# Turning x and the output in a low-rank mixer and LSTM kernel: VectorE's block transposes in place of TensorE's

## The chip, the cores and the metric

One core of a Trainium2 chip runs the whole program. The metric is the device time of one execution in microseconds (us); for the kernel before it is given as the median of three runs, beside one execution that was profiled.

## What is computed

x is (8, 1024, 512): 8 sequences (b), 1024 tokens (t), 512 features (d). Two layers, each added to its own input, with weights that partly come from a conditioning vector of each sequence:

```
c = layernorm(cond) * gamma + beta;  w = gelu(c @ W1 + bias1) @ W2 + bias2
a1, b1, a2, b2 = split(w) as (8, 512, 8)              # rank 8, one set per sequence
mid = gelu(x @ base_down + (x @ a2) @ b2^T)           # layer 0, per token
x   = 2x + mid @ base_up^T + (mid @ b1) @ a1^T        # x + (x + out)
z_t = x_t @ Wx + b + h_(t-1) @ Wh                     # layer 1, LSTM over 1024 steps
i, f, o = sigmoid(z_i, z_f, z_o);  g = tanh(z_g)
c_t = f * c_(t-1) + i * g;  h_t = o * tanh(c_t);  h_0 = cond
out = x + h
```

All in float32. The recurrence is strictly serial: step t + 1 needs h of step t.

## The kernel before

**Blocks.** The 1024 tokens are 32 blocks (`NBLK`) of 32 tokens (`TB`), all 8 sequences together, so a block is 256 columns (`TOK`) of features on partitions. A prologue computes the weights, and runs the mixer for blocks 0 and 1 and the projection for block 0. Then a loop of 16 iterations runs two blocks each (`nc.Fori(0, NBLK // 2)` on TensorE, ScalarE and VectorE, each with its own back edge). SP and GpSimd loop once per block.

**A step.** In step s of block n (s = 0 to 31) TensorE issues, in this order: its share of the projection of block n + 1 (`project`, L744), its share of the mixer of block n + 2 (`mix`), in some steps one y turn, in even steps the injection of xz into the z banks (`inject`, L774), and then the recurrence matmuls h @ Wh of this step (`recur`, L762; h and Wh each as two float16 parts), which wait for h of the step before (`h_ok`). VectorE then turns z from PSUM (L913 `to_lanes`), sums the parts (L918), ScalarE takes the tanh (L850), and the two engines alternate down to h (L941 to L954), for two halves of the features. GpSimd copies h into `hs` (L651 `keep_h`); VectorE waits for the copy of two steps before (`hs_ok`).

**The mixer by steps.** Step 0 and 1 turn x (L685), step 3 has the first low-rank product (L693, `UM_AT`), step 17 the second (L717, `VM_AT`); the terms of `mid` (L705, L710) and of the output (L727, L732) fill the other steps, one in even and two in odd ones (`spread`). Steps 0 and 1 have no term. VectorE takes the products in steps 4 and 18 (L896, L900) and writes the mixer's result `x2s` in steps 21, 24, 27 and 31 (L906).

**How x comes in.** SP loads a block as 8 DMAs, tokens on partitions, 2 KB runs (`load_x`, L198). GpSimd reorders the columns of the features into the order in which the rest of the kernel has them on partitions (`x_lane`, L208, "lanes"). TensorE turns it by 8 transposes (L685) into PSUM, and ScalarE copies that to `xT` (L821).

**How the output goes out.** In every fourth step (s % 4 == 0) GpSimd adds h of the block before and `x2s` for 128 columns into `y_t` (`y_sum`, L640). In the next step TensorE turns y_t into PSUM (`turn_y`, L754), and ScalarE scales it and puts its columns in order into `y_n` (`take_y`, L843). After four of these, SP stores half a block as 4 DMAs (L611). After the loop eight such rounds follow for the last block.

Of the kernel before, what the change touches and what calls it, by code (L numbers as in the profile page):

```python
# [13 lines left out]
P = 128  # L14
# [9 lines left out]
def lowrank_mixer_then_lstm(nc, x, cond, base_up, base_down, ln_gamma, ln_beta, W1, bias1,  # L24
# [35 lines left out]
    with ExitStack() as ctx:  # L60
# [32 lines left out]
        arena = sb("arena", [P, 28300], F32)  # L93
# [16 lines left out]
        xn = take(P, TT, D)  # L110
        xl = take(P, TT, D)
# [78 lines left out]
        x_v = x.rearrange("b (m t) d -> m b t d", t=TB)  # L190
        ld_xn = sem("ld_xn")
        xl_ok = sem("xl_ok")
        xT_ps = sem("xT_ps")

        def load_x(sp, m):

            for bt in range(NB):
                sp.dma_start(xn[TB * (bt % BPT):TB * (bt % BPT + 1), bt // BPT, :],  # L198
                             x_v[bass.ds(m & (NBLK - 1), 1), bt].rearrange("m t d -> (m t) d")).then_inc(ld_xn, 16)

        def x_lane(pool, m, tt):

            if tt == 0:
                pool.wait_ge(ld_xn, m * (16 * NB) + 16 * NB)
                if not isinstance(m, int) or m > 0:
                    pool.wait_ge(xT_ps, m * KC)
                pool.sem_inc(pace["pool"], 1)
            nc.gpsimd.tensor_copy(lane_view(xl[:, tt, :]), in_lanes(xn[:, tt, :])).then_inc(xl_ok, 1)  # L208

        with nc.Block() as block:  # L210
            @block.sync
            def _(sp):
# [23 lines left out]
                load_x(sp, 0)  # L236
# [3 lines left out]
            @block.gpsimd  # L240
            def _(pool):
                nc.gpsimd.memset(ident[:], 0.0).then_inc(ident_zero, 1)
                pool.wait_ge(ident_zero, 1)
                nc.gpsimd.affine_select(out=ident[:], in_=ident[:], compare_op=ALU.not_equal, fill=1.0,
                                        base=0, pattern=[[-1, P]], channel_multiplier=1).then_inc(ident_ok, 1)

                nc.gpsimd.memset(own[0:BR], 1.0).then_inc(own_step, 1)
                pool.wait_ge(own_step, 1)
                nc.gpsimd.affine_select(out=own[0:BR], in_=own[0:BR], compare_op=ALU.is_ge, fill=0.0, base=0,
                                        pattern=[[-R, NB], [0, TB]], channel_multiplier=1).then_inc(own_step, 1)  # L250
                pool.wait_ge(own_step, 2)
                nc.gpsimd.affine_select(out=own[0:BR], in_=own[0:BR], compare_op=ALU.is_ge, fill=0.0, base=R - 1,
                                        pattern=[[R, NB], [0, TB]], channel_multiplier=-1).then_inc(own_step, 1)
                pool.wait_ge(own_step, 3)
                pool.dma_start(own[BR:2 * BR], own[0:BR]).then_inc(ld_own, 16)

                pool.wait_ge(wmax_ok, 5)
                nc.gpsimd.partition_all_reduce(wexp, winv, P, RMAX).then_inc(wmax_all, 1)
                pool.wait_ge(ld_own, 16)

                pool.wait_ge(wlo_ok, 2 * KC)
                pool.wait_ge(h0_ps, 1)
                for q, rows in enumerate(lanes(Wx)):
                    pool.dma_start(wx32[32 * q:32 * q + 32], rows).then_inc(ld_wx, 16)
                pool.wait_ge(ld_wx, 16 * KC)

                for tt in range(TT):
                    x_lane(pool, 0, tt)
# [256 lines left out]
        y_t = take(P, P)  # L525
# [39 lines left out]
        y_ps = sem("y_ps")  # L565
# [7 lines left out]
        y_bank = banks[7]  # L573
        wh_v = [w[:].rearrange("p k (g q c) -> p k g q c", g=G, q=KC) for w in (wh_hi, wh_lo)]
        out_v = out.rearrange("b (m t) d -> m b t d", t=TB)
# [9 lines left out]
        UM_AT, VM_AT, MIX_END = 3, 17, 32  # L585
# [18 lines left out]
        with nc.Block() as block:  # L604
            @block.sync
            def _(sp):
                def store_y(n, tt):
                    sp.wait_ge(y_ok, n * (TT * KC) + (tt * KC + KC + 1))
                    sp.sem_inc(pace["sp"], 1)
                    for i in range(BPT):  # L610
                        sp.dma_start(out_v[bass.ds((n + NBLK - 1) & (NBLK - 1), 1), tt * BPT + i].rearrange(  # L611
                            "m t d -> (m t) d"), y_n[tt][TB * i:TB * (i + 1), :]).then_inc(st_y, 16)
# [3 lines left out]
                for m in range(1, 4):  # L616
                    sp.wait_ge(xl_ok, TT * m)
                    load_x(sp, m)
                for tt in range(TT):
                    sp.sem_inc(y_free[tt], 1)  # L620
                with nc.Fori(0, NBLK, engines=[mybir.EngineType.SP], hint_back_edge=True) as n:
                    store_y(n, 0)
                    sp.wait_ge(xl_ok, n * TT + TT * 4)
                    sp.sem_inc(pace["sp"], 1)
                    load_x(sp, n + 4)
                    store_y(n, 1)
                for tt in range(TT):
                    store_y(NBLK, tt)
                sp.wait_ge(ld_xn, 16 * NB * (NBLK + 4))
# [3 lines left out]
            def _(pool):  # L633
                def y_sum(n, k):

                    tt, B = k // KC, k % KC
                    if k == 0:
                        pool.wait_ge(hs_ok, n * TB + 2)
                    pool.wait_ge(y_ps, n * (TT * KC) + (k + 1))
                    nc.gpsimd.tensor_tensor(  # L640
                        y_t.rearrange("p (b t) -> p b t", t=TB),
                        hs_t[:, B * NB + tt * BPT:B * NB + (tt + 1) * BPT, bass.ds(((n + 1) & 1) * TB, TB)],
                        x2s_t[:, bass.ds(((n + 3) & (XS - 1)) * (KC * NB) + (B * NB + tt * BPT), BPT), :],
                        ALU.add).then_inc(y_add, 1)
# [11 lines left out]
                for m in range(1, 3):  # L656
                    for tt in range(TT):
                        x_lane(pool, m, tt)
# [9 lines left out]
                for k in range(TT * KC):  # L668
                    y_sum(NBLK, k)

            @block.tensor
            def _(pe):
                def mix(m, s):

                    if s < 2:
                        for B in (2 * s, 2 * s + 1):
                            if B == 0:
                                pe.wait_ge(xl_ok, m * TT + TT)
                            if B < 3:
                                if not isinstance(m, int) or m > 0:  # L680
                                    pe.wait_ge(x2_ok, m * KC)
                            else:
                                pe.wait_ge(xT_ok, m * KC + 1)
                            for tt in range(TT):
# [66 lines left out]
                def turn_y(n, k):  # L751
                    pe.wait_ge(y_add, n * (TT * KC) + (k + 1))
                    pe.wait_ge(y_ok, n * (TT * KC) + (k + 1))
                    nc.tensor.transpose(y_bank[:, 0:P], y_t, ident[:]).then_inc(y_ps, 1)  # L754

# [21 lines left out]
                pe.sem_inc(y_ps, 1)  # L777
# [8 lines left out]
                with nc.Fori(0, NBLK // 2, engines=[mybir.EngineType.PE], hint_back_edge=True) as r:  # L786
                    for blk in range(2):
                        n = 2 * r + blk
                        for s in range(TB):
# [5 lines left out]
                            if s % KC == 1:  # L795
                                turn_y(n, s // KC)
# [11 lines left out]
                for k in range(TT * KC):  # L808
                    turn_y(NBLK, k)

            @block.scalar
            def _(act):
# [24 lines left out]

                def take_y(n, k):
                    tt, B = k // KC, k % KC
                    act.wait_ge(y_ps, n * (TT * KC) + (k + 2))  # L840
                    if B == 0:
                        act.wait_ge(y_free[tt], n + 1)
                    nc.scalar.activation(y_n[tt].rearrange("a (q B p) -> a B q p", q=KC, B=KC)[:, B],  # L843
                                         y_bank[:, 0:P].rearrange("a (q p) -> a q p", q=KC), ACT.Copy,
                                         scale=1.0 / H_SCALE).then_inc(y_ok, 1)
# [17 lines left out]
                act.sem_inc(y_ok, 1)  # L863
# [8 lines left out]
                with nc.Fori(0, NBLK // 2, engines=[mybir.EngineType.Activation], hint_back_edge=True) as r:  # L872
                    for blk in range(2):
                        n = 2 * r + blk
                        for s in range(TB):
# [4 lines left out]
                            if s % KC == 1:  # L880
                                take_y(n, s // KC)
# [6 lines left out]
                for k in range(TT * KC):  # L888
                    take_y(NBLK, k)

            @block.vector
            def _(dve):
                def mix(m, s):
# [69 lines left out]
                for half in range(2):  # L963
                    dve.sem_inc(h_ok[half], 1)
                    dve.sem_inc(zt_ok[half], 1)
                for m in range(2):
                    for s in range(MIX_END):
                        mix(m, s)
# [5 lines left out]
                with nc.Fori(0, NBLK // 2, engines=[mybir.EngineType.DVE], hint_back_edge=True) as r:  # L974
                    for blk in range(2):
                        n = 2 * r + blk
                        for s in range(TB):
                            t = n * TB + s
                            par = s & 1
                            mix(n + 2, s)  # L980
                            dve.wait_ge(hs_ok, t + 1)
# [13 lines left out]
                            h_rest(1, par, t)  # L995

# [26 lines left out]
```

## Time and profile before

| | us |
|---|---|
| median of 3 runs (lowest, highest) | 4246.62 (4239.73, 4251.41) |
| the profiled execution, device time | 4240.1 |
| its span, first to last instruction | 4238.3 |
| TensorE matmul busy | 4085.0 (96%) |
| VectorE busy | 2618.3 (62%) |
| ScalarE busy | 1647.7 (39%) |
| GpSimd busy | 425.3 (10%) |

The clock granted to TensorE was 0.987 of full speed on average. Busy is the time in which at least one instruction of the engine was under way; matmuls overlap. "Idle before" is an engine's time without work ahead of an instruction, and what the arrow names ended it.

### The profile page before, as it was taken

To read this page: it belongs to the slowest core of one execution; us is meant where nothing else is said; L and a number is where in the kernel's file an instruction comes from. 1 tells how busy PE (TensorE), PEld (TensorE's weight loads), DVE (VectorE), ACT (ScalarE), POOL (GpSimd) and SP (SyncE) were. 2 spreads that over 40 slices of the span, in tenths; PEclk is the share of its full clock that TensorE was granted. 3 is DMA by queue.
4 is the path that set the end of the run, shared out by engine and by line. 5 is a ranking of instruction groups with operands and counts; after the bars stand their busy time and mean duration, and the time that the engine had idled before them with its cause. 6 is when DMAs were issued, how large, how long until landed. Compare 5 with 4: busy or idle time off the path is not lost.

```text
span 4238.3 us, 189048 instructions
## 1 busy us (share of the span) xinstructions
PE 4085.0 (96%) x76261; PEld 3293.3 (78%) x76261; DVE 2618.3 (62%) x14664; ACT 1647.7 (39%) x7215; POOL 425.3 (10%) x1375
## 2 busy tenths in 40 slices
PE   4899999999999999999999999999999999999998
PEld 2588787887878788787878878788787878878787
DVE  3256666666666666666666666666666666666665
ACT  0134443443434344444444444344443434434343
POOL 0101010111101011010010100001010000111011
PEclk8999999999999999999999999999999999999999
DMA  9400000000000000000000000000000000000000
GB/s 293 155 10 13 7 12 13 13 10 13 13 6 13 13 10 13 13 8 10 13 13 10 13 13 6 13 13 13 11 13 8 10 13 13 10 13 13 6 13 18
DMA packets 41319, 93.78 MB, mean 22 GB/s; under 512 B 11992, under 2 KB 11992, under 8 KB 39424
## 3 DMA queue, kind: packets, MB, share of 16 engines
q1 hardware_dynamic: 37200, 77.16, 6.0%
q8 instruction: 629, 10.31, 1.0%
q0 software_dynamic: 608, 4.26, 0.4%
q14 instruction: 242, 1.98, 0.2%
q10 hardware_dynamic: 2640, 0.08, 0.0%
HBM read 64.09 MB, written 17.30 MB: 19 GB/s over the span
## 4 chain that ended last, share of the span: by engine, by line
PE 90%; DVE 4%; issue 2%; ACT 1%; POOL 0%; DVEq 0%; POOLq 0%
PE bank L762 44%; PE bank L744 25%; PE bank L705 6%; PE bank L727 5%; PE bank L774 5%; DVE zt L913 2%; PE bank L710 1%; PE bank L732 1%; PE bank L717 1%; PE bank L693 1%; PE bank L754 1%; DVE z L918 1%; DVE parts L925 1%; ACT gt L850 1%; PE bank L685 1%
## 5 line engine op out<-in xcount | busy, mean ns | idle before, releaser
L762 PE MATMUL bank<-wh_hi,h_st 128*32 128x256 f16 x32768 | 1871.3, 274 | 18.3 <-DVE h_st L954 18.2
L762 PE MATMUL bank<-wh_lo,h_st 128*32 128x256 f16 x32768 | 1860.2, 273 | 0.2 <-issue 0.2
L913 DVE STREAM_TRANSPOSE zt<-bank 128x256 f32<-128x256 f32 x2048 | 913.1, 446 | 961.3 <-PE bank L762 961.3
L850 ACT ACTIVATE gt<-z 128x64 f32<-128x64 f32 x2048 | 525.1, 256 | 1955.1 <-DVE z L918 1806.5
L744 PE MATMUL bank<-arena,wx_l 128*128 (+1 forms) x4224 | 1202.9, 407 | 52.8 <-issue 50.9
L762 PEld LDWEIGHTS bank<-wh_hi,h_st 128*32 128x32 f16 x32768 | 873.2, 97 | 283.5 <-DVE h_st L954 251.6
L744 PEld LDWEIGHTS bank<-arena,wx_l 128*128 128x128 f32 x4224 | 722.5, 190 | 331.0 <-issue 270.3
L762 PEld LDWEIGHTS bank<-wh_lo,h_st 128*32 128x32 f16 x32768 | 876.7, 97 | 17.1
L651 POOL COPY arena<-hc 128x32 f32 x1024 | 245.7, 240 | 3593.2 <-DVE hc L946 3593.2
L925 DVE SCALAR_TENSOR_TENSOR parts<-gt 128x32 f32<-128x32 f32 x2048 | 393.3, 192 | 242.8 <-ACT gt L850 242.8
L861 ACT ACTIVATE tc<-gt 128x16 f32<-128x16 f32 x2048 | 423.9, 207 | 276.2 <-DVE gt L932 276.2
L918 DVE TENSOR_TENSOR z<-zt 128x64 f32<-128x64 f32 x2048 | 454.2, 222 | 35.2
L855 ACT ACTIVATE os<-gt 128x16 f32<-128x16 f32 x2048 | 442.1, 216 | 32.2
L941 DVE TENSOR_TENSOR h_st<-os,tc 128x16 f16<-128x16 f32 x2048 | 354.7, 173 | 161.6 <-ACT tc L861 161.6
L954 DVE TENSOR_TENSOR h_st<-hc,h_st 128x16 f16<-128x16 f32 x2048 | 358.3, 175 | 34.9
L946 DVE TENSOR_TENSOR hc<-os,tc 128x16 f32<-128x16 f32 x2048 | 344.7, 168 | 0.0
L932 DVE SCALAR_TENSOR_TENSOR gt<-parts 128x16 f32<-128x16 f32 x2048 | 344.4, 168 | 0.0
L774 PE MATMUL bank<-ident,arena 128*128 128x128 f32 x2048 | 312.4, 276 | 0.0
L834 ACT ACTIVATE arena<-bank,bias_z 128x256 f32<-128x256 f32 x528 | 300.8, 667 | 23.2 <-PE bank L744 23.2
L705 PE MATMUL bank<-arena,based 128*128 128x256 f32 x1088 | 300.5, 379 | 0.5 <-ACT arena L821 0.5
L727 PE MATMUL bank<-arena,baseu 128*128 128x256 f32 x1088 | 300.2, 379 | 0.0
L774 PEld LDWEIGHTS bank<-ident,arena 128*128 128x128 f32 x2048 | 259.8, 143 | 48.5
(112 smaller groups left out, 1603.1 us busy)
## 6 DMA issues: line engine op xcount, KB each, us to landing
arena<-in_L_cond_W_dram SPq DMA_DIRECT2D x16, 2048.0 KB, 17.9
arena<-in_x_dram SPq DMA_DIRECT2D x288, 64.0 KB, 1.8
out_dram<-arena SPq DMA_DIRECT2D x264, 64.0 KB, 1.7
arena<-in_L_cond_Wh_dram SPq DMA_DIRECT2D x4, 1024.0 KB, 21.2
arena<-in_L_cond_Wx_dram POOLq DMA_DIRECT2D x4, 1024.0 KB, 21.3
arena<-in_L_cond_W_dram SPq DMA_DIRECT2D x1, 1024.0 KB, 5.5
arena<-in_L_cond_base_up_dram SPq DMA_DIRECT2D x1, 1024.0 KB, 10.2
based<-in_L_cond_base_down_dram SPq DMA_DIRECT2D x4, 256.0 KB, 17.7
```

What stands on the lines that cost most here:

```text
L705: nc.tensor.matmul(mix_out(5 + lc)[:, 0:TOK], based[:, term, lc * P:(lc + 1) * P], xT[:, term, :], start=(term == 0), stop=False)
L727: nc.tensor.matmul(mix_out(10 + B)[:, 0:TOK], baseu[:, term, B * P:(B + 1) * P], midT[:, term, :], start=(term == 0), stop=False)
L744: mm = nc.tensor.matmul(proj_bank[i][:, 0:TOK], wx_l[:, kb, 2 * turn + i, :], x2s[:, bass.ds((m & (XS - 1)) * KC + kb, 1), :].rearrange("p ...
L762: mm = nc.tensor.matmul(z_bank[n_half][32 * q:32 * q + 4 * NB, 0:256], h_st[:, parity, kb, :], wh_v[part][:, kb, :, q, 64 * n_half:64 * n_ ...
L774: nc.tensor.matmul(z_bank[half][:, gp * P:(gp + 1) * P], xz[:, buf, 2 * half + gp, pair_at, :], ident[:], start=(gp == 0), stop=True, is_t ...
L850: nc.scalar.activation(gt[half][:, 0:8, :], z[half][:], ACT.Tanh, scale=gate_s).then_inc(gt_ok[half], 1)
L855: nc.scalar.activation(os_[half][:], gt[half][:, 4:6, :], ACT.Copy, bias=0.5 * H_SCALE, scale=0.5 * H_SCALE)
L861: nc.scalar.activation(tc[half][:], cell2[half], ACT.Tanh, scale=0.5).then_inc(tc_ok[half], 1)
L913: nc.vector.transpose(zt[half][:].rearrange("p a b -> p (a b)"), z_bank[half][:, 0:256]).then_inc(zt_ok[half], 1)
L918: nc.vector.tensor_tensor(z[half][:], zt[half][:, :, 2 * NB * par:2 * NB * par + NB], zt[half][:, :, 2 * NB * par + NB:2 * NB * (par + 1)] ...
L925: nc.vector.scalar_tensor_tensor(out=parts[half][:], in0=gt[half][:, 0:4, :], scalar=1.0, in1=gt[half][:, 6:10, :], op0=ALU.add, op1=ALU.m ...
L954: nc.vector.tensor_tensor(h_st[:, 1 - par, ch, hi + NB:hi + 2 * NB], hc[:, par, ch, :], h_st[:, 1 - par, ch, hi:hi + NB], ALU.subtract).th ...
```

## The change

- SP loads x with 32 tokens on 32 partitions for each quarter of the features: 4 DMAs a block, in runs of 512 bytes. Two buffers alternate, and blocks 0 and 1 are loaded in the first part of the prologue.
- `x_lane`, TensorE's x transposes and ScalarE's copies of them go. VectorE's `turn_x` writes `xT` straight from the loaded tile, by transposes of 32x32 blocks, two in step 0 and two in step 1.
- GpSimd's `y_sum` handles 256 columns in every eighth step and then scales them. VectorE turns them six steps later (`turn_y`), straight into `y_n`, and SP stores 4 DMAs per half block in runs of 512 bytes. TensorE's y turns and ScalarE's `take_y` go.
- SP's loop has two blocks per iteration.

```diff
-        def load_x(sp, m):
-            for bt in range(NB):
-                sp.dma_start(xn[TB * (bt % BPT):TB * (bt % BPT + 1), bt // BPT, :],
-                             x_v[bass.ds(m & (NBLK - 1), 1), bt].rearrange("m t d -> (m t) d")).then_inc(ld_xn, 16)
-        def x_lane(pool, m, tt):
...
-            nc.gpsimd.tensor_copy(lane_view(xl[:, tt, :]), in_lanes(xn[:, tt, :])).then_inc(xl_ok, 1)
+        x_v = x.rearrange("b (m t) (q j) -> m q t b j", t=TB, q=KC)
+        def load_x(sp, m, buf):
+            for q in range(KC):
+                sp.dma_start(xn[32 * q:32 * q + 32, buf],
+                             x_v[bass.ds(m & (NBLK - 1), 1), q].rearrange("m t b j -> (m t) b j")).then_inc(ld_x[buf], 16)
...
-        y_t = take(P, P)
+        y_t = take(P, 2 * P)
...
+        UM_AT, VM_AT, MIX_END, YT = 3, 17, 32, 8
...
# SP
                 def store_y(n, tt):
-                    sp.wait_ge(y_ok, n * (TT * KC) + (tt * KC + KC + 1))
+                    sp.wait_ge(y_ok, n * KC + (2 * tt + 3))
...
+                with nc.Fori(0, NBLK // 2, engines=[mybir.EngineType.SP], hint_back_edge=True) as r:
+                    for blk in range(2):
+                        n = 2 * r + blk
+                        store_y(n, 0)
+                        sp.wait_ge(xT_ok, n * KC + 2 * KC)
+                        sp.sem_inc(pace["sp"], 1)
+                        load_x(sp, n + 3, 1 - blk)
+                        store_y(n, 1)
...
# GpSimd
+                def y_sum(n, i):
+                    if i == 0:
                         pool.wait_ge(hs_ok, n * TB + 2)
+                    pool.wait_ge(y_ok, n * KC + (i + 1))
                     nc.gpsimd.tensor_tensor(
+                        y_t.rearrange("p (b c t) -> p b c t", b=2, c=KC),
+                        hs[:, :, 2 * i:2 * i + 2, bass.ds(((n + 1) & 1) * TB, TB)].rearrange("p c b t -> p b c t"),
+                        x2s[:, bass.ds(((n + 3) & (XS - 1)) * KC, KC), 2 * TB * i:2 * TB * (i + 1)].rearrange(
+                            "p c (b t) -> p b c t", b=2), ALU.add).then_inc(y_add, 1)
+                    pool.wait_ge(y_add, n * KC + (i + 1))
+                    pool.sem_inc(pace["pool"], 1)
+                    nc.gpsimd.tensor_scalar(y_t, y_t, 1.0 / H_SCALE, None, ALU.mult).then_inc(y_scaled, 1)
...
                     for s in range(TB):
-                        if s % KC == 0:
-                            y_sum(n, s // KC)
-                        if s % KC == 2 and s // KC in (1, 3):
-                            x_lane(pool, n + 3, s // (2 * KC))
+                        if s % YT == 0:
+                            y_sum(n, s // YT)
...
# TensorE, in mix
-                    if s < 2:
-                        for B in (2 * s, 2 * s + 1):
...
-                            for tt in range(TT):
-                                mm = nc.tensor.transpose(mix_out(B)[:, tt * P:(tt + 1) * P],
-                                                         xl[:, tt, B * P:(B + 1) * P], ident[:])
-                            mm.then_inc(xT_ps, 1)
...
-                            if s % KC == 1:
-                                turn_y(n, s // KC)
...
# ScalarE, in mix
-                    for B in (2 * s, 2 * s + 1) if s < 2 else ():
-                        act.wait_ge(xT_ps, m * KC + (B + 1))
-                        nc.scalar.activation(xT[:, B, :], mix_out(B)[:, 0:TOK], ACT.Copy).then_inc(xT_ok, 1)
...
-                            if s % KC == 1:
-                                take_y(n, s // KC)
...
# VectorE
+                def turn_x(m, s, buf, nth):
+                    for B in (2 * s, 2 * s + 1) if s < 2 else ():
+                        if B == 0:
+                            dve.wait_ge(ld_x[buf], 16 * KC * nth)
+                            if not isinstance(m, int) or m > 0:
+                                dve.wait_ge(x2_ok, m * KC)
+                        nc.vector.transpose(xT[:, B, :].rearrange("p (b t) -> p b t", b=NB),
+                                            xn[:, buf, :, 32 * B:32 * B + 32]).then_inc(xT_ok, 1)
+                def turn_y(n, i):
+                    dve.wait_ge(y_scaled, n * KC + (i + 1))
+                    if i % 2 == 0:
+                        dve.wait_ge(y_free[i // 2], n + 1)
+                    nc.vector.transpose(y_n[i // 2][:, 2 * P * (i % 2):2 * P * (i % 2 + 1)], y_t).then_inc(y_ok, 1)
...
                             par = s & 1
+                            turn_x(n + 2, s, blk, r + 2)
                             mix(n + 2, s)
+                            if s % YT == YT - 2:
+                                turn_y(n, s // YT)
                             dve.wait_ge(hs_ok, t + 1)
                             to_lanes(0, t)
```

## Rows read from the trace of the kernel before

**Rows 1.** The page's busy table: engine, busy us, share, instructions.

```profile
PE 4085.0 (96%) x76261; PEld 3293.3 (78%) x76261; DVE 2618.3 (62%) x14664; ACT 1647.7 (39%) x7215; POOL 425.3 (10%) x1375
```

**Rows 2.** Timeline of VectorE, L913 alone: start us, us, instruction, [idle before].

```profile
982.31 0.45 DVE L913 STREAM_TRANSPOSE zt<-bank 128x256 f32<-128x256 f32 x1 [0.82 <-PE bank L762]
...
986.10 0.45 DVE L913 STREAM_TRANSPOSE zt<-bank 128x256 f32<-128x256 f32 x1 [0.91 <-PE bank L762]
...
990.03 0.45 DVE L913 STREAM_TRANSPOSE zt<-bank 128x256 f32<-128x256 f32 x1 [1.06 <-PE bank L762]
...
997.72 0.45 DVE L913 STREAM_TRANSPOSE zt<-bank 128x256 f32<-128x256 f32 x1 [1.01 <-PE bank L762]
...
1005.29 0.45 DVE L913 STREAM_TRANSPOSE zt<-bank 128x256 f32<-128x256 f32 x1 [0.90 <-PE bank L762]
...
1043.79 0.45 DVE L913 STREAM_TRANSPOSE zt<-bank 128x256 f32<-128x256 f32 x1 [1.31 <-PE bank L762]
...
1101.14 0.45 DVE L913 STREAM_TRANSPOSE zt<-bank 128x256 f32<-128x256 f32 x1 [0.91 <-PE bank L762]
```

**Rows 3.** Timeline of the step s=5, VectorE and TensorE.

```profile
995.91 0.17 DVE L954 TENSOR_TENSOR h_st<-hc,h_st 128x16 f16<-128x16 f32 x1
...
996.12 0.27 PE L754 MATMUL bank<-ident,arena 128*128 128x128 f32 x1
```

**Rows 4.** Groups by line: busy us, mean ns | idle before, releasers.

```profile
L640 POOL TENSOR_TENSOR arena<-arena 128x128 f32 x256 | 116.9, 457 | 52.8 <-POOL arena L651 24.4 <-issue 13.5
...
L754 PE MATMUL bank<-ident,arena 128*128 128x128 f32 x264 | 75.2, 285 | 7.3 <-POOL arena L640 7.3
...
L685 PE MATMUL bank<-ident,arena 128*128 128x128 f32 x272 | 47.3, 303 | 1.4 <-PEq L210 1.1 <-ACT arena L821 0.3
```

**Rows 5.** TensorE behind a back edge, and a window: busy by engine, granted clock.

```profile
973.65 1.51 PE L744 MATMUL bank<-arena,wx_l 128*128 x4 [3.26 <-issue]
974.95 1.06 PE L685 MATMUL bank<-ident,arena 128*128 128x128 f32 x4
975.80 1.06 PE L774 MATMUL bank<-ident,arena 128*128 128x128 f32 x4
...
976.80:977.60 0.80, 0.80 (x17) 0.60 (x20) 0.00 (x0) 0.00 (x0) 0.00 (x0) 0.50 0.07 20
```

**Rows 6.** Timeline of the prologue, VectorE, two independent copies.

```profile
149.69 0.67 DVE L387 COPY arena<-bank 64x512 f32<-64x512 f32 x1
150.29 0.67 DVE L389 COPY b_t<-bank 128x512 f32<-128x512 f32 x1
```

**Rows 7.** The page's DMA queue (packets, MB, share) and issues of x.

```profile
q1 hardware_dynamic: 37200, 77.16, 6.0%
...
arena<-in_x_dram SPq DMA_DIRECT2D x288, 64.0 KB, 1.8
```

**Rows 8.** Timeline of the prologue, the first mixer's start.

```profile
154.01 0.70 PE L705 MATMUL bank<-arena,based 128*128 128x256 f32 x2 [0.47 <-ACT arena L821]
...
155.23 0.10 DVE L961 MEMSET gt<- 128x16 f32 x2
```

**Rows 9.** The chain that ended last, the tail.

```profile
4226.10 0.46 POOL arena L640
...
4234.43 0.28 ACT arena L843
```

**Rows 10.** Timeline around two sums of GpSimd.

```profile
1085.48 0.46 POOL L640 TENSOR_TENSOR arena<-arena 128x128 f32 x1 [0.16 <-issue]
...
1085.96 0.45 DVE L913 STREAM_TRANSPOSE zt<-bank 128x256 f32<-128x256 f32 x1 [0.90 <-PE bank L762]
...
1086.44 0.23 DVE L918 TENSOR_TENSOR z<-zt 128x64 f32<-128x64 f32 x1
...
1101.32 0.46 POOL L640 TENSOR_TENSOR arena<-arena 128x128 f32 x1 [0.81 <-POOL arena L651]
...
1101.63 0.23 DVE L918 TENSOR_TENSOR z<-zt 128x64 f32<-128x64 f32 x1
```

More of the change, by code:

```diff
@@ L105, in take @@
             return v.rearrange(f"z ({' '.join(names)}) -> z {' '.join(names)}", **dict(zip(names[1:], dims[1:])))
-        xn = take(P, TT, D)
-        xl = take(P, TT, D)
+        xn = take(P, 2, NB, P)
         kept = at[0]
@@ L189, in lowrank_mixer_then_lstm @@
         w2_v = W2.rearrange("(c p) (w n) -> w p c n", p=P, n=P * R)
[L190 to L193, printed above, removed]
-        def load_x(sp, m):
-            for bt in range(NB):
-                sp.dma_start(xn[TB * (bt % BPT):TB * (bt % BPT + 1), bt // BPT, :],
-                             x_v[bass.ds(m & (NBLK - 1), 1), bt].rearrange("m t d -> (m t) d")).then_inc(ld_xn, 16)
-        def x_lane(pool, m, tt):
[L203 to L207, printed above, removed]
-            nc.gpsimd.tensor_copy(lane_view(xl[:, tt, :]), in_lanes(xn[:, tt, :])).then_inc(xl_ok, 1)
+        x_v = x.rearrange("b (m t) (q j) -> m q t b j", t=TB, q=KC)
+        ld_x = [sem(f"ld_x{i}") for i in range(2)]
+        def load_x(sp, m, buf):
+            for q in range(KC):
+                sp.dma_start(xn[32 * q:32 * q + 32, buf],
+                             x_v[bass.ds(m & (NBLK - 1), 1), q].rearrange("m t b j -> (m t) b j")).then_inc(ld_x[buf], 16)
         with nc.Block() as block:
@@ L235, in _ @@
                 sp.dma_start(w2_sb[0], w2_v[WT - 1]).then_inc(ld_w2[0], 16)
-                load_x(sp, 0)
+                for m in range(2):
+                    load_x(sp, m, m)
                 sp.wait_ge(ld_based, 16 * KC)
@@ L572, in lowrank_mixer_then_lstm @@
         mix_bank = banks[4:7]
-        y_bank = banks[7]
         wh_v = [w[:].rearrange("p k (g q c) -> p k g q c", g=G, q=KC) for w in (wh_hi, wh_lo)]
-        out_v = out.rearrange("b (m t) d -> m b t d", t=TB)
+        out_v = out.rearrange("b (m t) (q j) -> m q t b j", t=TB, q=KC)
         x2s_t = x2s.rearrange("p c (b t) -> p (c b) t", t=TB)
@@ L607, in store_y @@
                 def store_y(n, tt):
-                    sp.wait_ge(y_ok, n * (TT * KC) + (tt * KC + KC + 1))
+                    sp.wait_ge(y_ok, n * KC + (2 * tt + 3))
                     sp.sem_inc(pace["sp"], 1)
-                    for i in range(BPT):
-                        sp.dma_start(out_v[bass.ds((n + NBLK - 1) & (NBLK - 1), 1), tt * BPT + i].rearrange(
-                            "m t d -> (m t) d"), y_n[tt][TB * i:TB * (i + 1), :]).then_inc(st_y, 16)
+                    for q in range(KC):
+                        sp.dma_start(out_v[bass.ds((n + NBLK - 1) & (NBLK - 1), 1), q, :, BPT * tt:BPT * (tt + 1)].rearrange(
+                            "m t b j -> (m t) b j"), y_n[tt][32 * q:32 * q + 32].rearrange("p (b j) -> p b j", b=BPT)
+                                     ).then_inc(st_y, 16)
                     sp.wait_ge(st_y, n * (16 * NB) + 16 * BPT * (tt + 1))
                     sp.sem_inc(y_free[tt], 1)
-                for m in range(1, 4):
-                    sp.wait_ge(xl_ok, TT * m)
-                    load_x(sp, m)
+                sp.wait_ge(xT_ok, KC)
+                load_x(sp, 2, 0)
                 for tt in range(TT):
                     sp.sem_inc(y_free[tt], 1)
[L621 to L626, printed above, removed]
+                with nc.Fori(0, NBLK // 2, engines=[mybir.EngineType.SP], hint_back_edge=True) as r:
[6 more added lines that the diff above has]
+                        store_y(n, 1)
                 for tt in range(TT):
                     store_y(NBLK, tt)
-                sp.wait_ge(ld_xn, 16 * NB * (NBLK + 4))
+                sp.wait_ge(ld_x[0], 16 * KC * (NBLK // 2 + 2))
+                sp.wait_ge(ld_x[1], 16 * KC * (NBLK // 2 + 1))
                 sp.wait_ge(st_y, 16 * NB * (NBLK + 1))
@@ L662, in _ @@
                     for s in range(TB):
-                        if s % KC == 0:
-                            y_sum(n, s // KC)
-                        if s % KC == 2 and s // KC in (1, 3):
-                            x_lane(pool, n + 3, s // (2 * KC))
+                        if s % YT == 0:
+                            y_sum(n, s // YT)
                         keep_h(s, (n & 1) * TB + s, n * TB + s)
-                for k in range(TT * KC):
-                    y_sum(NBLK, k)
+                for i in range(KC):
+                    y_sum(NBLK, i)
             @block.tensor
@@ L749, in project @@
                             mm.then_inc(proj_ps, 1)
[L751 to L754, printed above, removed]
                 def recur(parity, n_half, chunks, stop=False):
@@ L995, in _ @@
                             h_rest(1, par, t)
+                for i in range(KC):
+                    turn_y(NBLK, i)
 _INS = ['x', 'cond_1024', 'L0_cond_base_up', 'L0_cond_base_down', 'L0_cond_ln_gamma', 'L0_cond_ln_beta',
```

41 lines of the change are left out of this document (4 added, 37 removed).

## The prediction

> **What bounds the kernel now.** I read the busy table first: TensorE is busy for 4085.0 us of the 4238.3 us span [rows 1]. That looks like a kernel in which every matmul removed is time won. It is not, because the recurrence is a loop through three engines, so the second view is the timeline of one engine. The first `STREAM_TRANSPOSE` of L913 marks each of the 1024 steps, and the idle time in its brackets (from VectorE's last instruction of the step before) tells who was late [rows 2]. Their seven rows stand for s=1, 2, 3, 5, 7 and 17 of an even block and s=0 of an odd one. A plain step takes 986.10 - 982.31 = 3.79 us, with 0.91 us idle. In step s=1 of a block the idle is only 0.82 us, so that step takes 3.71 us, although TensorE turned two blocks of x and one of y in it: there VectorE and ScalarE (gates, cell, h) end last. Plain steps sit 0.08 us above this floor, because TensorE's filling work (projection, one or two mixer terms, the xz injection) ends that much after the new h is there. Steps that carry a y turn beside two mixer terms have 1.01 us (s=5), against 0.90 us for the same two terms without it (s=7). Step 17, with the low-rank term and a y turn, has 1.31 us; its twin s=3, low-rank term and no y turn, has 1.06 us. So: latency floor 3.71 us, plain step 3.79, y step 3.89, s=17 4.19. In the two iterations that I followed closely (four blocks) the lengths repeat to 0.05 us, but for one stall of VectorE per iteration.
>
> The third view is the two engines side by side at s=5: h was ready at 995.91 + 0.17 = 996.08 us, and TensorE was then at the turn of y (996.12 us) [rows 3]. That confirms who is late there.
>
> **The change, part by part.**
>
> *y turns leave TensorE* (264 turns, L754 [rows 4]). Per block of 32 steps, eight: s=1 gains nothing (on the floor); s=5, 9, 13, 21, 25, 29 give back 1.01 - 0.91 = 0.10 us each and then run at 3.79; s=17 falls to its twin, 1.31 - 1.06 = 0.25 us. That is 0.60 + 0.25 = 0.85 us a block, 32 blocks: 27.2 us. Taken at L754's own 285 ns it would be 264 x 0.285 = 75 us; I take the differences of steps, because the floor lies 0.08 us below a plain step.
>
> *x turns leave TensorE* (L685, 272 turns [rows 4]). s=1 is on the floor: nothing. s=0 of the odd blocks has 0.91 us idle [rows 2] and falls to 0.82: 0.09 x 16 = 1.4 us. s=0 of the even blocks comes behind the loop's back edge: TensorE stands for 3.26 us, and what follows runs at the 1.2 GHz level (granted clock 0.50) while VectorE has long been waiting [rows 5]. The four turns there take 975.80 - 974.95 = 0.85 us straight from the path. If the clock comes back at the same moment all the same, half of that is given back, since the recurrence's matmuls then run slow in the time freed: 0.43 us. 15 back edges: 6.5 us (up to 12.8).
>
> *ScalarE* loses 136 + 264 evacuations. It waits for z in every step; nothing won.
>
> *VectorE gains four x transposes and four y transposes a block*, each of 256 columns like L913's, 0.45 us. Reads from PSUM there and from SBUF here may differ; neither bound moves the sum unless the slot overflows. One y transpose (s=6, 14, 22, 30) in a slot of 0.9 us: free. Two x transposes stand in s=0 and in s=1, in a slot of 0.82 us. Two independent instructions in a row overlap: L387 lasts 0.67 us and L389 starts 0.60 us after it [rows 6]. So the second and the recurrence's own transpose are 0.45 - 0.07 = 0.38 us apart, and counted from the slot's beginning VectorE is free at -0.07 + 0.38 + 0.38 = 0.69 us: hidden with 0.13 us to spare. Without the overlap it is 0.90 us: 0.08 us late, 48 steps away from back edges, 3.8 us. I take 0.
>
> *GpSimd* drops its copies of x and does a sum of 256 columns and a scaling, four times a block. Before, a sum of 128 columns took 0.457 us [rows 4]; 256 columns take between once and twice that, 0.46 to 0.91 us, and the scaling, with one input, the same at most. I take 0.70 and 0.50 (a fixed part is in every instruction), at most 1.9 us with the hand-over, in a step of 3.79 us in which GpSimd has one copy: free by its own queue. VectorE waits for that copy two steps later, and y_t is turned six steps later.
>
> *DMA.* x comes in 4 transfers of 128 KB in place of 8 of 64 KB, which landed in 1.8 us [rows 7]. A block is now 1024 packets of 512 bytes, 64 for each of 16 engines. The queue's average packet costs 6.0% x 16 x 4238 / 37200 = 0.11 us [rows 7]; even at that price, for a quarter of the bytes, 7 us. The load is issued at s=14 and used 18 steps later (68 us). SP stands behind the store of y ahead of it, some microseconds. Hidden.
>
> *Prologue.* The first mixer's x turns now stand behind VectorE's memsets: L961 ends at 155.33, four transposes take it to 156.9, where the first L705 began at 154.01 [rows 8]: +2.9. The second mixer loses two waits and four turns: about -0.9. Net +2.0 us.
>
> *Tail.* The last block's eight rounds run from 4226.10 to 4234.71, 8.6 us [rows 9]. Now four rounds: sum 0.70 + scaling 0.50 + transpose 0.45 + three hand-overs of 0.1 = 1.9 us, 7.6 us: -1.0.
>
> Sum: -27.2 - 1.4 - 6.5 + 2.0 - 1.0 = -34.1 us. The profiled execution took 4240.1 us and would take 4206. The median of the runs shown is 6.5 us above it, so 4246.6 - 34.1 = 4212.5 us.
>
> **A page's rule against it.** In the odd blocks one sum of GpSimd ran beside VectorE's chain: L640 from 1101.32 to 1101.78 us, and L918, whose two inputs are both in SBUF, started at 1101.63, 0.49 us after its transpose (1101.14), and took 0.23 us; without such company it starts 0.48 us after it, 1085.96 to 1086.44 [rows 2, 10]. The Trainium skill ("SBUF — State Buffer", section "SBUF: two separate sides") says that a VectorE instruction with two SBUF inputs and a GpSimd instruction hold a shared port in turns, the later one fully blocked until the earlier ends. By that rule L918 should have waited until 1101.78, 0.15 us more than the row shows; the trace doesn't agree, though spans of GpSimd are rough and this is a small overlap. The sum above goes by the row.
>
> **Rivals.**
>
> *A. GpSimd's longer work blocks VectorE: slower.* The sum before began 0.48 us ahead of L913 and ended as it started [rows 10], so GpSimd mostly never met the chain. Now its two instructions end between 0.5 and 1.4 us after that start, and L918 starts 0.48 us after it. If they exclude each other, L918 of four steps a block is up to 0.9 us late, less the 0.08 us by which these even steps stand above the floor. At 0.45 us: 0.37 x 128 = 47 us, 4212 + 47 = 4259 us. It decides for slower from 0.35 us on (0.27 x 128 = 34). For it: the length and place of the work, and the page. Against it: the overlap in rows 10. At 0.2 us it only takes 15 us: 4228.
>
> *B. VectorE's slot overflows, or it waits for its code or x.* The SBUF-sourced, strided transposes would have to take 0.6 us; s=0 and s=1 then lose 0.35 us, 48 times, 17 us: 4229. One stall of this kind exists already.
>
> *C. The back edges give more*: the full 0.85 us (6 us more) and both halves of the prologue and tail well: 4204.
>
> *D. Nothing comes of it:* the y steps stay at 3.89 us because something else, not the turn, sets them. s=7 speaks against it. 4244.
>
> **How the numbers follow.** Forecast 0.62 (4206 to 4218); C 0.10; B, and A in its small form, 0.12 (4220 to 4233); D 0.07; A in its large form 0.09. The range 4200 to 4233 leaves out D, A's large form and the outer part of C. A measurement of this kernel can tell about 0.3% (12.7 us) from no change. Faster: 0.62 + 0.10 + most of the 0.12, 0.82; same 0.10; slower 0.08.
>
> **What would show it.** L913's idle time: 0.91 instead of 1.01 at s=5, 9, 13, 21, 29, about 1.06 at s=17, and at s=0 and s=1 a filled slot with the recurrence's transposes 3.71 us apart. Behind the back edge the first L762 should start about 0.85 us sooner after the projection. L918 should follow its L913 by 0.48 us also where GpSimd sums; 0.6 or more would be rival A. New idle time in front of the x transposes with a DMA as its cause, or steps over 3.8 us at s=0 and 1, would be B. The forecast is wrong if y steps keep 3.89 us or if plain steps get longer.

## The result, and where the 93 us came from

The changed kernel takes 4151.52 us (median of 4 runs, 4150.48 to 4156.82) against 4244.57 us before (median of 4, 4239.73 to 4251.41): ratio 0.9782, 95% interval 0.9765 to 0.9799, 2.2% faster. The forecast was 4212 us with a range of 4200 to 4233: the sign was right, the size was not, and the range missed. The profiled execution's span fell from 4238.3 to 4149.3 us, by 89.0 us.

The busy table and the code queue of the changed kernel (engine, busy us, share, instructions; packets, MB, share):

```profile
PE 3996.3 (96%) x75725; PEld 3202.8 (77%) x75725; DVE 2731.7 (66%) x14932; ACT 1543.0 (37%) x6815; POOL 474.4 (11%) x1305
...
q8 instruction: 612, 10.03, 1.0%
```

TensorE is still busy for 96% of the span: this view could not tell a kernel that is bound by it from one that is not [rows 1], and it cannot tell the two kernels apart. The first transposition of each step (L874 here, L913 before) can. The starts of all 1024 of them in both traces give this account, by position in the iteration of 64 steps (totals over the run, us):

| stretch | before | after | difference | forecast |
|---|---|---|---|---|
| over the back edge into s=0, 15 times, mean | 9.14 | 4.33 | -72.2 in all | -6.5 |
| y steps s=5, 9, 13, 21, 25, 29, each | 3.89 | 3.78 to 3.79 | -20.9 | -19.2 |
| s=17, each | 4.19 | 3.94 | -8.3 | -8.0 |
| s=0 of odd blocks, each | 3.79 | 3.71 | -1.3 | -1.4 |
| a stall of VectorE, once per iteration | s=25 | s=31 | +1.2 | 0 |
| s=1 of odd blocks, each | 3.73 | 4.07 | +5.5 | 0 |
| first step's start (prologue) | 229.58 | 235.28 | +5.7 | +2.0 |
| last step to the end (tail) | 15.5 | 17.3 | +1.9 | -1.0 |

The other s=1 gives -0.5, all other steps together -0.1. The sum is -89.0 us, the difference of the spans. Without the back edge it is -16.8 us, where the forecast had -27.6.

VectorE's timeline of the changed kernel, first transposition of a step (start us, us, instruction, idle before), for s=63, s=0 (no idle in front of it), s=5, s=17 and s=31, to be held against [rows 2]:

```profile
962.29 0.45 DVE L874 STREAM_TRANSPOSE zt<-bank 128x256 f32<-128x256 f32 x1 [0.35 <-PE bank L729]
...
965.91 0.77 DVE L845 STREAM_TRANSPOSE arena<-arena 128x256 f32<-128x256 f32 x2 [0.74 <-issue]
966.60 0.42 DVE L874 STREAM_TRANSPOSE zt<-bank 128x256 f32<-128x256 f32 x1
...
985.59 0.45 DVE L874 STREAM_TRANSPOSE zt<-bank 128x256 f32<-128x256 f32 x1 [0.90 <-PE bank L729]
...
1031.18 0.45 DVE L874 STREAM_TRANSPOSE zt<-bank 128x256 f32<-128x256 f32 x1 [0.99 <-PE bank L729]
...
1084.48 0.45 DVE L874 STREAM_TRANSPOSE zt<-bank 128x256 f32<-128x256 f32 x1 [0.71 <-PE bank L729]
```

s=5 has 0.90 us of idle where it had 1.01, s=17 has 0.99 where it had 1.31. The stretch over the back edge is 966.60 - 962.29 = 4.31 us. It ended before with TensorE; now it ends with VectorE, which stands 0.74 us with no cause in the profile and then makes two x transposes 0.35 us apart.

TensorE on the same edge. The waits with nothing in the profile as their cause, ahead of the projection's first matmul (us in total, times, longest), first of the kernel before, then of the changed one:

```profile
PE bank L744 <- issue: 50.9, 15, 3.8
```

```profile
PE bank L716 <- issue: 3.1, 15, 0.3
```

The changed kernel's two windows behind the edge (busy us of each engine, granted clock next to last but two):

```profile
962.80:964.80 2.00, 1.78 (x20) 1.38 (x20) 1.60 (x12) 1.19 (x6) 0.00 (x0) 1.00 0.03 8
964.80:966.80 2.00, 1.69 (x61) 1.33 (x56) 1.23 (x6) 0.00 (x0) 0.79 (x2) 1.00 0.03 8
```

TensorE no longer stands for 3.4 us, and the granted clock stays at 1.00 (2.4 GHz); before, it was 0.50 (1.2 GHz) behind the stall [rows 5]. That is 47.8 us of idle time gone; the other 24 us of the 72.2 are put down, by subtraction, to matmuls that no longer ran at the lower level. Nothing in the change says that it does this. The Trainium skill ("Runtime: NRT & Kernel Launch", section "Instruction fetch mechanics") says that code is fetched in blocks, in sequence, and that a taken branch to a block not at hand makes the engine wait for a transfer. The 3.26 us ahead of L744 [rows 5] agree with that. No row names what ended this wait, so that it is a wait for code is argued; that it goes by the placement of the code is shown by runs 1 to 4.

### The profile page after: what moved, and what is told of

Read it like the earlier page. It is cut to its first block, busy times and chain, and to the rows that moved or that the text cites. A ratio compares the mean times of both kernels' runs of the same rounds, so it can differ in the third digit from the quotient of the medians.

```text
span 4149.3 us, 186212 instructions
## 1 busy us (share of the span) xinstructions
PE 3996.3 (96%) x75725; PEld 3202.8 (77%) x75725; DVE 2731.7 (66%) x14932; ACT 1543.0 (37%) x6815; POOL 474.4 (11%) x1305
## 4 chain that ended last, share of the span: by engine, by line
PE 90%; DVE 5%; issue 1%; ACT 1%; POOL 0%; DVEq 0%; POOLq 0%
PE bank L729 45%; PE bank L716 25%; PE bank L677 6%; PE bank L699 6%; PE bank L741 5%; DVE zt L874 2%; PE bank L682 1%; PE bank L704 1%; DVE z L879 1%; PE bank L665 1%; PE bank L689 1%; DVE parts L886 1%; ACT gt L800 1%; DVE h_st L915 0%; DVE h_st L902 0%
## 5 line engine op out<-in xcount | busy, mean ns | idle before, releaser
L874 DVE STREAM_TRANSPOSE zt<-bank 128x256 f32<-128x256 f32 x2048 | 912.5, 446 | 745.1 <-PE bank L729 738.5
L879 DVE TENSOR_TENSOR z<-zt 128x64 f32<-128x64 f32 x2048 | 464.6, 227 | 35.2
## 6 DMA issues: line engine op xcount, KB each, us to landing
arena<-in_L_cond_Wh_dram SPq DMA_DIRECT2D x4, 1024.0 KB, 20.9
```

What stands on the lines that cost most here:

```text
L874: nc.vector.transpose(zt[half][:].rearrange("p a b -> p (a b)"), z_bank[half][:, 0:256]).then_inc(zt_ok[half], 1)
L879: nc.vector.tensor_tensor(z[half][:], zt[half][:, :, 2 * NB * par:2 * NB * par + NB], zt[half][:, :, 2 * NB * par + NB:2 * NB * (par + 1)] ...
```

## Experiments

The back edge is the disputed step. **Placement theory:** its cost depends on where head and end of TensorE's loop fall in the code blocks; the change shifted them. **Removal theory:** the x turns at the loop's head, or their waits, caused it. Runs 1 to 8 are one execution each. The time up to the first step differs by several microseconds between them, so they are read by the lengths of their steps; 9 to 12 have four or five executions.

**1 to 4. The loop's head moved, nothing else.** The loop takes an option that pads the code ahead of it, so that its first instruction lies at a given slot, counted within 256 instructions:

```diff
-with nc.Fori(0, NBLK // 2, engines=[mybir.EngineType.PE], hint_back_edge=True) as r:
+with nc.Fori(0, NBLK // 2, engines=[mybir.EngineType.PE], hint_back_edge=True,
+             head_slot={mybir.EngineType.PE: 0}) as r:
```

> The kernel before, unchanged but for where its TensorE loop lies in memory: the first instruction of the loop of 16 iterations is put at slot 0 of a fetch block of 256 instructions. Placement theory (the 3.3 us in which TensorE stands behind each of the 15 back edges, and the slow clock that follows, come from where head and end of the loop fall in their code blocks; the change only shifted them): the stretch over the back edge changes with the slot, somewhere among the slots tried it falls from 9.1 us to under 5.5 us, and the kernel by 50 us or more, with not one transpose removed. Removal theory (the x turns or their waits at the loop's head cause the stall): 9.1 us in every slot, 4240 us.

> As the run before it, head of TensorE's loop at slot 128. Placement theory: another back edge than at slot 0 or than 9.1 us, in one of the two. Removal theory: 9.1 us and 4240 us again.

> The changed kernel, with the head of TensorE's loop at slot 0. Placement theory: its back edge is as fragile, so in one of the slots it loses its 4.3 us and goes to 8 us or more, the kernel to 4205 us or more. Removal theory: 4.3 us and 4152 us in every slot.

> As the run before it, head at slot 128. Placement theory: 4.3 us or 8 to 9 us by the slot. Removal theory: 4.3 us.

| kernel | slot | mean over the back edge, us | time, us |
|---|---|---|---|
| before | as it was | 9.14 | 4241.44 (beside these runs) |
| before | 0 | 7.53 | 4221.0 |
| before | 128 | 4.06 | 4168.16 |
| changed | as it was | 4.33 | 4151.5 |
| changed | 0 | 4.33 | 4148.85 |
| changed | 128 | 6.18 | 4180.23 |

The kernel before, with all its transposes, loses its stall at slot 128; the changed one gets a stall back there. Every other step of the iteration keeps its length to 0.01 us in the two runs of the kernel before (only s=1 of the changed one at slot 128 is 0.1 us longer). The timeline of TensorE and a window behind it, kernel before at slot 0:

```profile
975.35 1.40 PE L744 MATMUL bank<-arena,wx_l 128*128 x4 [2.77 <-issue]
...
976.00:978.00 2.00, 2.00 (x10) 1.76 (x9) 0.00 (x0) 0.75 (x2) 0.46 (x1) 0.52 0.00 0
```

and at slot 128:

```profile
966.20 1.13 PE L744 MATMUL bank<-arena,wx_l 128*128 x4 [0.22 <-issue]
...
965.90:967.90 2.00, 1.78 (x15) 1.56 (x12) 1.57 (x11) 1.19 (x6) 0.00 (x0) 1.00 0.04 12
```

Same instruction, same line: 2.77 us of waiting and the 1.2 GHz level in one, 0.22 us and 2.4 GHz in the other. Removal theory falls: the stall went with nothing removed. The expectation that the changed kernel would go to 8 us or more at a bad slot was too high (6.18).

**5. TensorE's load put back into the changed kernel**, as transposes of the identity into a free bank:

```diff
+                    if s < 2:
+                        for B in (2 * s, 2 * s + 1):
+                            for tt in range(TT):
+                                nc.tensor.transpose(y_bank[:, (tt + 1) * P:(tt + 2) * P], ident[:], ident[:])
...
+                            if s % KC == 1:
+                                nc.tensor.transpose(y_bank[:, 0:P], ident[:], ident[:])
```

> The changed kernel (head of TensorE's loop at slot 0) with TensorE's transposes put back as dummies of the identity into a free bank, at the places where the x turns and y turns were; nothing waits for them. Step theory (a turn in a step that TensorE ends costs 0.10 us there, the low-rank step 0.25, nothing on the floor): the y steps are back at 3.89 us, s=17 at 4.19, the rest as in a_pe0: 28 us more. Placement theory: the loop is as long again as before, so the back edge goes from 4.33 us to what the kernel before had at slot 0, 7.5 us: 48 us more; together about 4222 us, the time of b_pe0. If the back edge stays at 4.3 us, it is not the length of the loop that sets it: 4177 us.

4253.25 us. The steps came as expected: s=5, 9, 13, 21, 25, 29 at 3.89 us, s=17 at 4.19 or 4.20. Its timeline at s=5:

```profile
1008.69 0.45 DVE L881 STREAM_TRANSPOSE zt<-bank 128x256 f32<-128x256 f32 x1 [1.01 <-PE bank L734]
```

1.01 us of idle, as in [rows 2]: what the y turn costs is TensorE's time in that step, and nothing of VectorE or ScalarE. The total, 4253.25, missed the expected 4222 us, because the back edge went to 8.90 us, not to 7.5. With the head at the same slot 0 that is 4.57 us more an edge, so the head's slot alone does not set it. The added wait stands ahead of the loop's first matmul, and so ahead of the dummies at its head (here, and below, without them):

```profile
PE bank L721 <- issue: 47.3, 16, 3.3
```

```profile
PE bank L716 <- issue: 5.4, 16, 1.8
```

Whether the place of the loop's end makes it, or something else in the longer loop, this run does not separate. The code queue shows the longer loop, here with the dummies and, below, without them:

```profile
q8 instruction: 613, 10.04, 1.0%
```

```profile
q8 instruction: 597, 9.78, 1.0%
```

16 packets more, one for each iteration. The count of packets alone doesn't set the stall: the kernel before has 614 of them at slot 0 and at slot 128, and the changed one as it was has 612 with its edge at 4.33 us.

**6. GpSimd's sum held back until z is in PSUM.** This and the next go for s=1 of the odd blocks. The changed kernel there, VectorE and GpSimd in order of time:

```profile
1087.29 0.77 DVE L845 STREAM_TRANSPOSE arena<-arena 128x256 f32<-128x256 f32 x2
...
1088.19 0.45 DVE L874 STREAM_TRANSPOSE zt<-bank 128x256 f32<-128x256 f32 x1
1088.43 0.72 POOL L627 TENSOR_TENSOR arena<-arena 128x256 f32 x1 [0.80 <-POOL arena L641]
...
1088.67 0.57 DVE L879 TENSOR_TENSOR z<-zt 128x64 f32<-128x64 f32 x1
1089.16 0.44 DVE L874 STREAM_TRANSPOSE zt<-bank 128x256 f32<-128x256 f32 x1
1089.35 0.85 POOL L634 TENSOR_SCALAR arena<-arena 128x256 f32<-128x256 f32 x1 [0.19 <-POOL arena L627]
1089.71 0.21 DVE L879 TENSOR_TENSOR z<-zt 128x64 f32<-128x64 f32 x1
```

L879 takes 0.57 us in place of 0.22, and ends 0.08 us after GpSimd's sum does (0.09 by these rounded numbers); it does so in 15 of the 16 iterations. The second L879 runs beside GpSimd's scaling and takes 0.21.

```diff
 if s % YT == 0:
+    pool.wait_ge(z_ps[0], n * TB + s + 1)
     y_sum(n, s // YT)
```

> The changed kernel (head at slot 0) with GpSimd's four sums a block made to wait until the first half of z is in PSUM, so that each runs beside VectorE's first addition of two SBUF inputs (L880). Port theory (the two exclude each other): that addition ends only after the sum, 0.57 us long in place of 0.22 in all four steps, as it is once in two blocks now; the steps s=0, 8, 16, 24 of each block take about 4.07 us, 0.28 us more in 7 of 8 places: 4149 + 0.28 x 110 = 4180 us. Slot theory (s=1 of the odd block is long because VectorE's slot is filled by two x transposes): L880 stays at 0.22 us, the time at 4149 us.

4173.61 us, 25 us more than a_pe0's 4148.85. s=9 and 25 took 4.03 to 4.04 us in place of 3.78, s=17 went from 3.94 to 4.04, s=1 of the even blocks from 3.67 to 3.85, and s=1 of the odd ones fell from 4.08 to 3.91. The meeting in s=8, which makes the s=9 that follows longer:

```profile
1004.27 0.45 DVE L875 STREAM_TRANSPOSE zt<-bank 128x256 f32<-128x256 f32 x1 [0.91 <-PE bank L730]
1004.47 0.73 POOL L627 TENSOR_TENSOR arena<-arena 128x256 f32 x1 [0.83 <-PE bank L730]
...
1004.76 0.52 DVE L880 TENSOR_TENSOR z<-zt 128x64 f32<-128x64 f32 x1
```

Again the addition ends 0.08 us after the sum. Port theory holds; the price per meeting was 0.1 to 0.26 us, not the 0.28 expected, so the time was 4173.61 and not 4180.

**7. The sums one step later.**

```diff
-                        if s % YT == 0:
+                        if s % YT == 1:
```

> The changed kernel (head at slot 0) with GpSimd's sums in steps 1, 9, 17, 25 in place of 0, 8, 16, 24, so that the first of a block no longer starts late behind GpSimd's own back edge. Port theory: the long step of the odd block (4.07 us) falls to 3.71 to 3.79 us, 16 x 0.3 = 5 us less: 4144 us. Slot theory: it stays at 4.07 us.

4150.29 us, where 4144 were expected. The long step went from 4.08 to 3.71 us, 5.9 us in all, as the port theory says; slot theory falls. 3.4 us of them came back: s=3 of the first iteration took 5.97 us once, and s=2 rose from 3.79 to 3.82 in the even and 3.84 in the odd blocks. The rest is the time up to the first step, 237.43 us against 233.29 in the changed kernel at slot 0, so the total shows no gain.

**8. VectorE's head moved** to slot 0, with `head_slot` for VectorE's loop (TensorE's stays at 0).

> The changed kernel (head of TensorE's loop at slot 0) with the head of VectorE's loop at slot 0 too. Code theory for VectorE (the 0.28 us in one step per iteration, s=31 now and s=25 before, is a fetch of its code at a block boundary): the long step moves to another place of the iteration or goes away; everything else stays, back edge within 1 us, total within 10 us of 4149. Against it: the long step stays at s=31, set by the work in it (the x2 write of L867).

4158.66 us, 9.8 more than at TensorE's slot 0 alone: 4.6 in the steps, 5.3 ahead of the first step. The long step left s=31 (3.71 us) and appeared at s=15 and s=30, 4.15 us each. VectorE's timeline at s=15, with no instruction of its own since 1026.57:

```profile
1027.84 0.45 DVE L874 STREAM_TRANSPOSE zt<-bank 128x256 f32<-128x256 f32 x1 [1.27 <-PE bank L729]
```

The work in s=31 isn't the cause; the place of the code is. The profile names TensorE as the releaser here, but its recurrence matmuls ran from 1026.08 us, one every 0.11 us, with no pause; the idle time is 0.37 us over the usual 0.90.

**9 to 11. Timed.**

> The kernel before with nothing changed but TensorE's loop head at slot 128, timed. Placement theory: 4168 us (ratio 0.983 to the kernel before), so that of the 2.2% that the change won, 1.7 or so are had without it.

> The changed kernel with TensorE's loop head at slot 0, timed: 4149 us, as the changed kernel itself. Against the run before it, that is what the change is worth once placement is taken out: 19 us, 0.45%.

c_early moves three of the four x transposes of a block forward, each behind the last use of its part of `xT`:

```diff
-                            turn_x(n + 2, s, blk, r + 2)
+                            if s == 0:
+                                turn_x(n + 2, KC - 1, blk, r + 2)
                             mix(n + 2, s)
+                            if s in (23, 26, 29):
+                                turn_x(n + 3, (23, 26, 29).index(s), 1 - blk, r + 2 + blk)
```

> The changed kernel (TensorE's head at slot 0) with three of the four x transposes of a block done one block ahead, in steps 23, 26 and 29, where their part of xT is free, and one in step 0. Theory (behind the back edge VectorE comes last: 0.74 us until its code is there, and then two x transposes): the back edge falls from 4.33 us by one transpose, 0.35 us, to about 4.0: 5 us; and if a full slot in s=1 had any part in the 4.07 us there, that falls too, otherwise it stays. 4144 us. Against: the back edge stays at 4.33 us, because TensorE's own code fetch ends as late.

| kernel | median us (lowest, highest; 4 runs) | ratio to before, 95% interval |
|---|---|---|
| before, slot 128 | 4167.96 (4166.0, 4175.32) | 0.9828 (0.9806 to 0.985) |
| changed, slot 0 | 4153.13 (4151.13, 4156.67) | 0.9792 (0.9773 to 0.9811) |
| c_early | 4144.63 (4143.68, 4146.31) | 0.977 (0.9751 to 0.9789) |

With the back edge cheap in both, the change is worth 4167.96 - 4153.13 = 14.8 us, 0.36% (19 us, 0.45% were expected); the spans of the profiled executions differ by 17.5 us. At the edge itself it then costs 0.27 us (4.06 to 4.33), 4.1 us in all. In c_early the back edge fell from 4.33 to 3.89 us, 6.6 us in all. s=1 of the odd blocks stayed at 4.08 with no x transpose left in it. s=1 of the even blocks rose from 3.67 to 3.90, 3.8 us in all:

```profile
966.33 0.45 DVE L846 STREAM_TRANSPOSE arena<-arena 128x256 f32<-128x256 f32 x1 [0.62 <-issue]
966.69 0.41 DVE L875 STREAM_TRANSPOSE zt<-bank 128x256 f32<-128x256 f32 x1
966.77 0.72 POOL L628 TENSOR_TENSOR arena<-arena 128x256 f32 x1 [0.81 <-POOL arena L642]
967.14 0.44 DVE L880 TENSOR_TENSOR z<-zt 128x64 f32<-128x64 f32 x1
```

VectorE, now earlier, met the sum there too (0.44 in place of 0.22 us): a gain in one place that made a meeting in another. The forecast of 4144 us came true by luck in part: VectorE's long step s=31 also went, from 4.07 to 3.71 us, 5.7 us in all, which the expectation did not have.

**12. Both put together**, the sums in steps 5, 13, 21, 29 on top of c_early.

> The kernel of c_early with GpSimd's sums in steps 5, 13, 21 and 29, far from its own back edge, where each starts half a microsecond ahead of VectorE's chain. Port theory: the two long steps where a late sum meets the addition of two SBUF inputs go back to the floor, s=1 of the odd block from 4.08 to about 3.71 us and s=1 of the even block from 3.90 to about 3.68, 9 us together: 4136 us. If the steps stay long, the sum is not their cause: 4145 us. A shift of VectorE's or GpSimd's code is not expected to matter, since GpSimd's loop keeps its length.

4141.03 us (5 runs, 4139.93 to 4145.92), ratio 0.9757, interval 0.9744 to 0.977; 4136 were expected. Both steps went to the floor, 3.67 and 3.71 us. 6.3 us of the 9 were lost in one place: in the first block VectorE waits at s=6 for GpSimd, which is late after the prologue:

```profile
263.60 0.45 DVE L853 STREAM_TRANSPOSE arena<-arena 128x256 f32<-128x256 f32 x1 [5.97 <-POOL arena L635]
```

The turn stands too near behind the sum there. A later turn was not tried.

## The prediction against the runs, step by step

**Back edge: the step that failed.** "The four turns there take 0.85 us straight from the path ... 15 back edges: 6.5 us." It measured 72.2 us. The prediction read the 3.26 us in front of L744 and the clock of 0.50 behind it [rows 5], took both as fixed, and priced only the turns that stood behind them. But that wait had no cause in the profile, and a change that shortens TensorE's loop moves its code. It should have been a term with two ends: 0 and about 4.8 us an edge. Those ends could even be read: the wait of 3.3 us times 15, plus what runs at half clock. The kernel before at slot 128 shows that as much is won with no transpose removed: 5.08 us an edge, 76.2 us in all, and 73 us of its time (4240.93 to 4167.96). Where the edge is cheap in both kernels, the change makes it 0.27 us longer, so the -6.5 us became +4.1. Whether a given change pays it or wins it was not to be known from the trace, so the range had to reach to about 4140 us.

**y turns:** 27.2 us predicted, 29.2 measured; s=17 fell to its twin as said. Run 5 shows the cause. The turns' own 285 ns would have given 75 us. The reason given for the smaller sum was wrong: the y steps fell to 3.78 us, still above the floor of 3.71, so the floor did not limit them. TensorE's timeline of the kernel before, from the first projection matmul to the first recurrence matmul, at s=5 and at s=7:

```profile
994.29 1.13 PE L744 MATMUL bank<-arena,wx_l 128*128 x4
...
996.32 0.29 PE L762 MATMUL bank<-wh_hi,h_st 128*32 128x256 f16 x4
...
1001.97 1.13 PE L744 MATMUL bank<-arena,wx_l 128*128 x4
...
1003.89 0.29 PE L762 MATMUL bank<-wh_hi,h_st 128*32 128x256 f16 x4
```

That is 2.03 us with the turn and 1.92 without: the turn's 285 ns lie for the most part beside its neighbours, and it delays what follows by 0.11 us. (At s=17 the same turn delays it by 0.26 us.)

**x turns away from the edge:** 1.4 predicted, 1.3 measured.

**VectorE's slot:** the two x transposes took 0.77 us together; s=0 and s=1 fit, as the 0.07 us of overlap [rows 6] said. Behind the back edge they did not. There VectorE is last now: its 0.74 us of wait without a cause in the profile and the two transposes set the 4.33 us. The prediction had "VectorE has long been waiting", true only while TensorE stalled.

**GpSimd:** the durations, from the groups by line (busy us, mean ns):

```profile
L634 POOL TENSOR_SCALAR arena<-arena 128x256 f32<-128x256 f32 x132 | 112.0, 849 | 25.8 <-POOL arena L627 25.8
...
L627 POOL TENSOR_TENSOR arena<-arena 128x256 f32 x128 | 93.3, 729 | 33.3 <-POOL arena L641 24.2 <-issue 7.9
```

The sum of 0.70 us was right, the scaling costs 0.85, not 0.50: more than the sum with its two inputs. In the tail's four rounds that is 1.4 us of the 2.9 by which the tail missed (+1.9 where -1.0 was forecast); another 1.1 us is one wait of GpSimd, 1.68 us ahead of the second sum where the next ones have 0.56.

**Rival A and the page's rule.** Rival A was real in its small form: 5.5 us, in one step of 64. The prediction set the rule of the Trainium skill ("SBUF — State Buffer", section "SBUF: two separate sides") aside by one row, L918 at 1101.63 beside a sum that ended at 1101.78 [rows 10]. That row could not tell: L918 ended at 1101.86, 0.08 us after the sum, just as the blocked additions do in run 6 and in the changed kernel. An addition takes 0.22 us, so the overlap of 0.15 us was too short to show a wait. The trace of the kernel before held a full meeting too, in the first iteration, and its step took 4.00 us:

```profile
352.59 0.45 POOL L640 TENSOR_TENSOR arena<-arena 128x128 f32 x1 [1.12 <-issue]
352.60 0.52 DVE L918 TENSOR_TENSOR z<-zt 128x64 f32<-128x64 f32 x1
```

The measurement now agrees with the rule for GpSimd's sum with two inputs. For its scaling, one input, it doesn't: L879 ran beside it in 0.21 us, and at s=8, 16 and 24 in 0.27 to 0.31 us, which is longer but ends well ahead of the scaling; these steps did not get longer.

```profile
997.25 0.85 POOL L634 TENSOR_SCALAR arena<-arena 128x256 f32<-128x256 f32 x1 [0.19 <-POOL arena L627]
997.43 0.29 DVE L879 TENSOR_TENSOR z<-zt 128x64 f32<-128x64 f32 x1
```

**Prologue:** +5.7 where +2.0 was forecast. The turns behind the memsets cost about what was said (2.9): the first mixer matmul moved from 154.01 to 159.13, of which 2.0 us were already there at the last adapter tile (145.95 against 143.94), whose weights arrived later. Together that is 5.1 of the 5.7 us; the 0.9 us that the second mixer was to give back do not show. The first step's start lies between 229.6 and 239.0 us over the profiles here, so single microseconds of it can't be read.

**The rivals' codes:** B's stall of VectorE's code did not grow, it moved (s=25 to s=31), C was far too small, D did not happen.

## What to carry to other kernels

Idle time behind a loop's back edge that no semaphore explains is a term of its own, and any edit that changes the length of the loop or of what precedes it can win or lose all of it; move the loop's head before crediting an edit, and compare versions with the edge at its best. For the steps inside, take differences between twin steps of the timeline (same work, with and without the piece), not durations. And when an operation moves to GpSimd or grows there, look at which VectorE instruction with two SBUF inputs it will run beside, rather than at either engine's free time.

## What the runs showed of the hardware that was not expected

- The wait behind a taken back edge of the same loop was 0.22, 2.77 or 3.26 us by placement alone, and behind an idle TensorE of 3 us the granted clock was 0.50, where it was still 1.00 during the idle time (970.4 to 973.6 us) and stays at 1.00 without it: 9.14 against 4.06 us for the same stretch.
- VectorE has waits without a cause in the profile inside its loop, 0.28 to 0.37 us, once or twice an iteration at fixed steps, which move with its head.
- An addition of two SBUF inputs on VectorE ends 0.08 us after a GpSimd sum that it meets (0.57, 0.52, 0.44 us in place of 0.22); GpSimd's scaling of one tile does not hold it to its end (0.21 to 0.31 us).
- GpSimd's scaling of 256 columns by a constant takes 849 ns, its sum of two tiles of that size 729 ns.
